# A recommender kernel on one core: the one-hot permutation and the category lookup in float32 instead of bfloat16 parts, with another order of the last two chunks of a group

## The edit

The keys and side features are kept as one float32 array (`moving`) and permuted by one float32 product per block, where there were three bfloat16 products; `pick`, `hot` and the category table are float32 too, and the steps that made the bfloat16 parts are gone from ScalarE and VectorE. The rank lookup is fifteen fused instructions (compare, multiply and sum) instead of one wide product and one wide reduction. The counting row (`count_ps`) lies in another PSUM bank, and the next `pick` is written after the logits of the group are added. The first chunk's layer for the clamped row no longer waits for `pick`; the permutation does. The chunk before a group's last finishes its scores before it transposes the last chunk; the last chunk finishes its scores and its sum before the next group's first chunk is copied, and for the last group that next chunk is left out. A group has at least 6 chunks instead of 5.

```diff
-MIN_CHUNKS = DEPTH + 1
+MIN_CHUNKS = DEPTH + 2
...
-        v3 = sb("v3", [P, G1, SW], BF16)
+        moving = sb("moving", [P, G1, VW])
...
-        pick = sb("pick", [P, G1, P], BF16)
+        pick = sb("pick", [P, G1, P])
...
-        tab_parts = sb("tab_parts", [P, NV + 1, 3 * CD], BF16)
-        tab_rest = sb("tab_rest", [P, 2, NV + 1, CD])
-        hot = sb("hot", [P, NV + 1, P], BF16)
-        cd_T = sb("cd_T", [3 * CD, P])
+        hot = sb("hot", [P, NV + 1, P])
...
-        count_ps = psM0[:, 2 * P:3 * P]
+        count_ps = psM1[:, 2 * P:3 * P]
...
-            sp.dma_start(side_nat[:, :, :], grouped(a["side"])).then_inc(side_loaded, 16)
+            sp.dma_start(side_all[:, 1, :], grouped(a["side"])[:, 0, :]).then_inc(side_loaded, 16)
+            sp.dma_start(moving[:, :, L:VW], grouped(a["side"])[:, 1:G, :]).then_inc(side_loaded, 16)
...
+            act.activation(count_ps, iota, ACT.Copy).then_inc(counted, 1)
...
-                act.wait_ge(z_ready, 3 * k - 2)
-                act.activation(z_nat[:, part, :], part_y[:, :, :], ACT.Relu, bias=c_span, scale=-1.0
+                act.wait_ge(z_ready, 2 * k - 1)
+                act.activation(moving[:, part, 0:L], part_y[:, :, :], ACT.Relu, bias=c_span, scale=-1.0
                                ).then_inc(z_ready, 1)
-                act.wait_ge(z_ready, 3 * k - 1)
-                act.activation(v1[:, part, 0:L], z_nat[:, part, :], ACT.Copy).then_inc(z_ready, 1)
...
-            copy_rows(0, 0)
             act.wait_ge(bias_done, 1)
-            act.activation(count_ps, iota, ACT.Copy)
...
-            act.activation(tab_parts[:, :, 0:CD], tab, ACT.Copy).then_inc(tab_step, 1)
-            for k in range(1, 3):
-                act.wait_ge(tab_rested, k)
-                act.activation(tab_parts[:, :, k * CD:(k + 1) * CD], tab_rest[:, k - 1, :, :], ACT.Copy
-                               ).then_inc(tab_step, 1)
...
+                next_rows(t)
+                weigh(t)
                 if kind == 0:
                     act.wait_ge(perm_done, g + 1)
                     act.activation(moved[:, :], psV[:, 0:W], ACT.Copy)
...
+            def chunk_before_last(t):
+
+                first_layer(t)
+                second_layer(t)
+                weigh(t)
+                next_copy(t)
+                next_hist(t)
+                next_rows(t)
+
+            def last_chunk_of(g, t):
+
+                first_layer(t)
+                second_layer(t)
+                weigh(t)
+                with act.If(g < G - 1):
+                    next_copy(t)
+                    next_hist(t)
+                    keep_item(g + 1)
+                    next_rows(t)
...
-                chunk(g, act.snap(before + last_chunk), 4, last=True)
+                chunk_before_last(act.snap(before + one_before))
+                last_chunk_of(g, act.snap(before + (one_before + 1)))
...
             def permute(g):
 
+                pe.wait_ge(pick_ready, g + 1)
                 pe.wait_ge(moved_ready, g + 1)
                 for k in range(G1):
-                    pe.matmul(psV[:, 0:VW], pick[:, k, :], v1[:, k, :], start=(k == 0), stop=False,
-                              skip_group_check=True)
-                    pe.matmul(psV[:, 0:VW], pick[:, k, :], v2[:, k, :], start=False, stop=False,
-                              skip_group_check=True)
-                    ins = pe.matmul(psV[:, L:VW], pick[:, k, :], v3[:, k, :], start=False, stop=(k == G1 - 1),
-                                    skip_group_check=True)
+                    ins = pe.matmul(psV[:, 0:VW], pick[:, k, :], moving[:, k, :], start=(k == 0), stop=(k == G1 - 1))
                 ins.then_inc(perm_done, 1)
...
                     pe.wait_ge(m0_ready, slot * 2 + (1 + h))
+                    pe.wait_ge(pick_ready, slot + 1)
                     ins = pe.matmul(psM1[:, 0:P], mw1[:, h, :], m0[:, h * P:(h + 1) * P], start=(h == 0), stop=(h == 1))
...
-                    ins = pe.matmul(psX[0:3 * CD, 2 * P:3 * P], tab_parts[0:rows, k, :], hot[0:rows, k, :],
+                    ins = pe.matmul(psX[0:CD, 2 * P:3 * P], tab[0:rows, k, :], hot[0:rows, k, :],
                                     start=(k == 0), stop=(k == NV))
                 ins.then_inc(cd_done, 1)
...
-                    pe.wait_ge(pick_ready, g + 1)
-                    pe.matmul(psM0[:, 0:P], w_last[:, :], itemT[0:D, bass.ds(g * P, P)], start=True, stop=True
-                              ).then_inc(last_l1, 1)
...
-                pe.wait_ge(copied, t * 2 + (2 * DEPTH + 3))
...
+                if kind == 1:
+                    turn_late(g)
+                if kind == 2:
+                    early(g)
+                add_item(g)
+                scores(t)
                 if kind == 0:
                     pe.wait_ge(last_h2, g + 1)
                     pe.matmul(last_ps, hl2[:, :], w2[0:H2, 0:1], start=True, stop=True).then_inc(last_l3, 1)
-                if last:
-                    turn_item(g + 1)
-                    pe.wait_ge(item_kept, g + 2)
-                    add_item(g + 1)
                 add_hist(t + 1)
                 if kind == 0:
                     permute(g)
...
+            def chunk_before_last(g, t):
+
+                product(t)
+                second_layer(t)
+                add_item(g)
+                scores(t)
+                next_hist(t)
+                add_hist(t + 1)
+
+            def last_chunk_of(g, t):
+
+                product(t)
+                second_layer(t)
+                scores(t)
+                with pe.If(g < G - 1):
+                    next_hist(t)
+                    turn_item(g + 1)
+                    pe.wait_ge(item_kept, g + 2)
+                    add_item(g + 1)
+                    add_hist(t + 1)
...
+            chain(dve.tensor_scalar(plan[:, 64 + G:64 + 2 * G], psM1[0:1, 0:G], -2.0, None, ALU.add))
...
             chain(dve.tensor_scalar(in_group[:, :], in_group[:, :], 0.0, float(SLOTS), ALU.max, ALU.min))
             dve.tensor_tensor(in_group[:, :], in_group[:, :], in_later[:, :], ALU.add).then_inc(slots_ready, 1)
 
-            dve.wait_ge(side_loaded, 16)
-            dve.tensor_tensor(side_nat[:, :, 0:2].rearrange("p g k -> p k g"), key_base[:, :, :], key_far[:, :, :], ALU.add)
-            chain(dve.tensor_copy(side_nat[:, :, S_CAT:S_CAT + 2].rearrange("p g k -> p k g"), row_nat[:, 2:4, :]))
-            dve.tensor_copy(side_all[:, 1, :], side_nat[:, 0, :])
-            rest = side_nat[:, 1:G, :]
-            chain(dve.tensor_copy(v1[:, :, L:VW], rest))
+            dve.wait_ge(side_loaded, 32)
+            dve.tensor_copy(side_all[:, 1, S_CAT:S_CAT + 2].rearrange("p (k o) -> p k o", o=1), row_nat[:, 2:4, 0:1])
+            dve.tensor_copy(moving[:, :, L + S_CAT:L + S_CAT + 2].rearrange("p g k -> p k g"), row_nat[:, 2:4, 1:G])
+            dve.tensor_tensor(moving[:, :, L:W].rearrange("p g k -> p k g"), key_base[:, :, 1:G], key_far[:, :, 1:G],
+                              ALU.add).then_inc(side_ready, 1)
             dve.wait_ge(slots_summed, 1)
             chain(dve.tensor_scalar(slots_of[:, :], psL2[0:1, 0:T], 1.0, None, ALU.max))
             dve.sem_inc(slots_ready, 1)
             dve.wait_ge(pool_zeroed, 1)
             sum_before(0, 0, 1)
             finish(0, sum_of(0), 0)
-            dve.wait_ge(mlp_loaded, 16)
-            rest_of_tab(1)
-            rest_of_tab(2)
-
-            chain(dve.tensor_tensor(side_rest[:, 1:G, :], rest, v1[:, :, L:VW], ALU.subtract))
-            chain(dve.tensor_copy(v2[:, :, L:VW], side_rest[:, 1:G, :]))
-            dve.tensor_tensor(v3[:, :, :], side_rest[:, 1:G, :], v2[:, :, L:VW], ALU.subtract)
-            dve.wait_ge(z_ready, 9)
-            chain(dve.tensor_tensor(v2[:, :, 0:L], z_nat[:, :, :], v1[:, :, 0:L], ALU.subtract))
-
             dve.wait_ge(ranked_done, 1)
-            chain(dve.tensor_tensor(
-                found[:, :, :], same[:, :, :],
-                psV[:, 0:W + 1].rearrange("p (o c) -> p o c", o=1).broadcast_to([P, G1, W + 1]), ALU.mult))
-            chain(dve.tensor_reduce(rank0[:, :], found[:, :, :], AX.X, ALU.add))
+            for g in range(G1):
+                ins = dve.scalar_tensor_tensor(out=found[:, g, :], in0=levels, scalar=level[:, g + 1:g + 2],
+                                               in1=psV[:, 0:W + 1], op0=ALU.is_equal, op1=ALU.mult,
+                                               accum_out=rank0[:, g:g + 1])
+            chain(ins)
             chain(dve.tensor_tensor(rank_down[:, :], rank0[:, :], tie_n[:, :], ALU.add))
             chain(dve.tensor_scalar(rank[:, :], rank_down[:, :], -1.0, G1 * P / 2.0 - 1.0, ALU.mult, ALU.add))
 
...
                 find_ids(g)
                 spread(g)
                 dve.wait_ge(rank_step, g + 1)
-                dve.wait_ge(m0_ready, g * 2 + 2)
+                gather_logits(g)
                 pick_group()
-                gather_logits(g)
 
                 chunks = dve.snap(last_chunk + 1)
```

(118 more changed lines are left out.)

38 lines of the change are left out of this document (13 added, 25 removed).

## The computation

```python
u_emb, i_emb = user_W[user_id], item_W[item_id]
c_emb, d_emb = cat_W[item_category], dur_W[item_dur_bkt]
hist = hist_W[history_seq]
tb = jnp.broadcast_to(i_emb[:, None, :], hist.shape)
feat = jnp.concatenate([hist, tb, hist * tb, hist - tb], axis=-1)
h = jax.nn.relu(feat @ aW0 + ab0)
h = jax.nn.relu(h @ aW1 + ab1)
scores = (h @ aW2 + ab2)[..., 0]
scores = jnp.where(history_seq == 0, -1e9, scores)
pooled = jnp.einsum('bl,bld->bd', jax.nn.softmax(scores, axis=-1), hist)
x = jnp.concatenate([u_emb, i_emb, c_emb, d_emb, user_dense, item_dense, pooled], axis=-1)
h = jax.nn.relu(x @ mW0 + mb0)
h = jax.nn.relu(h @ mW1 + mb1)
return jax.nn.sigmoid((h @ mW2 + mb2)[..., 0])
```

## The kernel as it stood

| what | value |
|---|---|
| median of 3 runs | 1057.76 us (1055.51 to 1059.99) |
| the profiled execution | 1057.73 us, span 1055.8 us, mean granted TensorE clock 0.841 |
| TensorE busy | 753.4 us (71%) |
| VectorE busy | 674.5 us (64%) |
| ScalarE busy | 406.2 us (38%) |
| GpSimd busy | 764.7 us (72%) |

### One profiled run, no edit

How to read it: one execution, slowest core, us unless ns; L and a number is a source line. 1 busy time by engine, 2 the same in 40 slices (tenths; PEclk the granted TensorE clock), 3 DMA queues, 4 the chain that set the end, 5 groups by cost and what they waited for, 6 DMA issues and landing times.

```text
span 1055.8 us, 17052 instructions
## 1 busy us (share of the span) xinstructions
PE 753.4 (71%) x3417; PEld 422.5 (40%) x3418; DVE 674.5 (64%) x2067; ACT 406.2 (38%) x913; POOL 764.7 (72%) x810
## 2 busy tenths in 40 slices
PE   4367787868787887776676877677777674777665
PEld 2144343535343544443343434334344342434433
DVE  7767667676767676657475676757667474664543
ACT  6323544444443433333333444333434243333333
POOL 5756677777777777777777777777777777777770
PEclk9668997989797868888886898888889798877887
DMA  4116211111111111111111111111111111111121
GB/s 147 26 20 22 26 27 27 26 27 26 27 27 27 27 27 27 27 27 26 27 27 26 27 27 27 27 27 27 27 27 27 26 27 27 27 26 27 27 25 3
DMA packets 42615, 30.37 MB, mean 29 GB/s; under 512 B 28704, under 2 KB 28848, under 8 KB 42608
## 3 DMA queue, kind: packets, MB, share of 16 engines
q0 software_dynamic: 25728, 26.40, 15.5%
q1 hardware_dynamic: 16880, 3.90, 1.7%
HBM read 29.79 MB, written 0.01 MB: 28 GB/s over the span
## 4 chain that ended last, share of the span: by engine, by line
POOL 36%; issue 19%; PE 4%; POOLq 3%; DMA 1%; ACT 1%; DVE 1%; ACTq 0%; DVEq 0%; SPq 0%
POOL hist_in L439 36%; POOLq L454 2%; DMA hist_in<-in_table,idx 1%; PE psL L677 1%; PE psL L682 1%; PE psT L665 1%; PE psL L755 1%; ACT hist_pe L510 0%; POOLq L459 0%; PE psS L784 0%; POOLq L452 0%; ACT rows_x L516 0%; PE psX L672 0%; POOLq L456 0%; DMA idx<-rows_all 0%
## 5 line engine op out<-in xcount | busy, mean ns | idle before, releaser
L439 POOL DMA_INDIRECT hist_in<-in_table,idx x804 | 763.4, 950 | 263.9 <-issue 242.0
L677 PE MATMUL psL<-itemT,aw 128*128 (+1 forms) x216 | 150.8, 789 | 9.6 <-ACT itemT L521 9.6
L665 PE MATMUL psT<-cst,hist_pe 128*128 128x128 f32 x432 | 82.6, 322 | 88.9 <-ACT hist_pe L510 88.7
L978 DVE TENSOR_TENSOR pT<-psT,itemT 128x512 f32<-128x512 f32 x108 | 74.7, 692 | 109.2 <-ACT hT L571 78.7
L682 PE MATMUL psL<-hT,aw 128*128 128x512 f32 x216 | 142.9, 749 | 0.0
L992 DVE TENSOR_REDUCE rows_x<-prod 128x585 f32 (+1 forms) x108 | 129.5, 1199 | 17.0 <-DVE prod L987 14.7
L755 PE MATMUL psL<-pT,aw 128*128 128x512 f32 x214 | 129.1, 689 | 7.8 <-DVE pT L978 5.5
L763 PE MATMUL psL<-h,aw 128*64 128x256 f32 x428 | 74.5, 429 | 75.7 <-ACT h L556 75.5
L556 ACT ACTIVATE h<-psL,aw 128x512 f32<-128x512 f32 x107 | 73.5, 687 | 140.8 <-PE psL L755 140.3
L987 DVE TENSOR_TENSOR prod<-rows_x,psS 128x585 f32<-128x585 f32 x108 | 82.8, 766 | 65.7 <-ACT psS L549 36.7
L549 ACT ACTIVATE psS<-score,neg_max 128x9 f32<-128x9 f32 x107 | 29.1, 272 | 201.8 <-DVE neg_max L1109 201.8
(11 more groups left out here) (210 smaller groups left out, 1042.7 us busy)
## 6 DMA issues: line engine op xcount, KB each, us to landing
hist_in<-in_table,idx POOLq DMA_INDIRECT x804, 2.4
idx<-rows_all SPq DMA_DIRECT2D x108, 4.0 KB
hist_nat<-in_history SPq DMA_DIRECT2D x3, 500.0 KB, 6.0
mw<-in_mlp SPq DMA_DIRECT2D x1, 658.5 KB, 7.4
aw<-in_attention SPq DMA_DIRECT2D x1, 420.5 KB, 7.4
cst<-in_consts SPq DMA_DIRECT2D x1, 348.5 KB, 3.1
side_nat<-in_side SPq DMA_DIRECT2D x1, 272.0 KB, 6.7
first<-in_first SPq DMA_DIRECT2D x1, 132.0 KB, 2.3
```

Of the source, the lines that this page charges most:

```text
L439: pool.indirect_dma_start(out=hist_in[:, p, j, :], out_offset=None, in_=a["table"], in_offset=bass.IndirectOffsetOnAxis(ap=idx[p][:, j:j + ...
L665: ins = pe.transpose(psT[:, q * P:(q + 1) * P], hist_pe[:, q * P:(q + 1) * P], ident)
L677: pe.matmul(psL1[:, :].rearrange("p (q n) -> p q n", q=PAIRS), w_item, item, start=True, stop=False)
L978: dve.tensor_tensor(pT[:, :].rearrange("p (q n) -> p q n", q=PAIRS), psT[:, :].rearrange("p (q n) -> p q n", q=PAIRS), item, ALU.mult).the ...
```

## Timing with the edit

New time over old: 1.0813, so slower.

The changed kernel takes 1144.71 us (median of 4 runs, 1139.39 to 1145.15) against 1057.38 us before: a ratio of 1.0813, with a 95% interval of 1.0773 to 1.0852. It is some 87 us slower. The profiled execution has a span of 1142.7 us; its mean granted TensorE clock is 0.847, as before (0.841).

A forecast was written before the change was run, and what follows sets the result against it. The prediction took GpSimd's gathers to bound the kernel's middle, the float32 permutation being just absorbed by TensorE's waits. Gains of 6 + 3 + 5 = 14 us from 1057.38 us gave 1044 us, between 1035 and 1055 us.

The forecast's parts named there:

- The new order of the last chunks adds room: In each group's last chunks: the new order was counted as extra room for the longer float32 permutation, with no size given.
- GpSimd bounds the middle of this kernel: Middle: gathers take 763.4 us, issue 242.0, other waits only 21.9, so faster TensorE or VectorE gains only at start and end.
- The float32 permutation: In each group: fifteen float32 products take 9.1 us against 3.5, 5.6 us more, just taken up by TensorE's 5.5 us waits.
- The 3.5 us for the old products: In each group: the old permutation's time, taken as 55.4 us over 16 groups.
- The way to the other side: Per group: permutation, lookup and later pick exceed the slack by 2 us, compute bounds, near 1076 us; slower had chance 0.09.
- The start: Before the first gather: without bfloat16 parts and TensorE's wait for the pick, 6 us go; early groups' waits give 3 us.
- the 9 us counted for the start: Start and early groups: 6 us before the first gather plus 3 us of the other early waits.
- The end: After the last softmax: 5 us gained, 3 us from unread work and some 2 us from finishing scores before transposes.
- The 3 us for what nobody reads: At the end: next item, transpose and two unread layers hold TensorE until 1048.2 us; about 3 us of these 6 gained.
- the 2 us for the scores: At the end: finishing scores before transposes gives some 2 us more.

The follow-up runs named there:

- run 76: Not a run label: "over the run 76 more packets" counts instruction packets, 81 in the changed kernel (1144.71 us) against 5 in the kernel before.

## Afterwards

### Why the prediction was wrong

The prediction was 1044 us, a small gain on 1057.38; the kernel takes 1144.71.

The main cause is the new order of the last two chunks of a group. With it alone in the kernel before, the time rose by 44 us to 1099.26 us (ratio 1.0403, 1.0375 to 1.0432); with it alone taken back out of the changed kernel, the time fell from 1144.71 to 1053.17 us (ratio to before 0.9973, 0.9956 to 0.9991). The four cases together:

| | order of before | new order |
|---|---|---|
| bfloat16 parts | 1055 to 1058 us | 1099.26 us |
| float32 and the rest of the change | 1053.17 us | 1144.71 us |

What failed, and what held:

- **"The new order of the last chunks adds room": wrong in sign.** This was the step that decided. The prediction took finishing a chunk's scores before the next chunk's copy and transposes for a gain. The old order is an overlap: the copy of the next chunk starts 0.6 us after a chunk's first ReLU and its transposes and products run while the softmax is computed. Finishing the scores first puts both chains in series: from the second to last chunk's ReLU to the last one's it takes 9.84 us instead of 5.06. Behind the idle stretch that this makes, TensorE's granted clock stands at 0.50 to 0.52, and two products take 2.07 and 1.91 us instead of 1.10 and 1.02. At the group's end the sum and its scaling now stand ahead of the next group's item, and 11.2 us became 15.58; with these two alone moved back behind the item and the sorting steps the stretch took 11.71 us, but the whole kernel still 1140.43 us (ratio to before 1.0793, 1.0742 to 1.0844), as the first chunk of the next group then took 13.96 us instead of 11.59.
- **"GpSimd bounds the middle of this kernel": held only as long as compute stayed below the gathers.** The prediction set only the permutation against this bound, and put nothing for the new order. The slack was small: 5.5 us per group of waits for landed chunks. The last two chunks took 9.2 us more per group (7.2 us with the new order alone in the kernel before), so the bound changed sides: ScalarE's 89.5 us of waits for landed chunks vanished, and GpSimd's waits besides issue grew from 21.9 to 115.5 us.
- **The float32 permutation: the danger was seen, its size was not right, and it was not the cause.** Forecast were 9.1 us for fifteen products, 5.6 us more than before. They take 6.1 us (97.7 us busy over 16 groups); the forecast scaled the mean of a product over both levels of the clock, and the granted clock behind a group's first ReLU is 1.00. The 3.5 us for the old products came out by luck: the 55.4 us behind it are the row of one of three products per block, but as the three overlap, all of them together took 3.5 us too (138.88 to 142.41 us in the second group). The chunk that carries the permutation and the one after it take 3.3 us more (11.59 and 7.26 us against 9.11 and 6.49). In the old order the gathers cover that: 1053.17 us. Only once the new order has made compute the bound does it show; the rest of the change then adds 45 us to the 1099 us. How this divides between permutation, lookup and pick was not tried. Per group the changed kernel is longer than the one with the order alone in the permutation's two stretches (3.2 us), at the group's end (15.58 against 14.03 us) and, by 0.4 us, in the second to last chunk; it is shorter by 2.0 us in chunks 2 and 3. The group's end goes with the clock: in both kernels it takes some 14.0 us where TensorE's granted clock is 0.63 or 0.64, and 15.4 to 15.6 us where it is 0.50 to 0.52.
- **The way to the other side was named, with the wrong lever.** The prediction's own rival, a group whose compute outgrows its gathers, is what happened; but it asked for permutation, lookup and pick to outgrow the slack, put 1076 us on it, and gave it less than one chance in ten. The order was counted as relief in it.
- **The start: right in mechanism, but the gain did not last.** The wide bfloat16 step and the gather's wait of 6.44 us are gone; the first pick starts 7.8 us earlier, and the second group's first ReLU comes at 130.7 instead of 134.3 us. In the first 130 us GpSimd waits 3.0 us for ScalarE where it waited 14.3. Even with the old order put back, where these waits were 3.8 us, it then waited 10.6 us for row numbers in the groups that follow, and the kernel was only 0.3% faster than before: of the 9 us counted for the start, some 3 us came even then.
- **The end: right in direction, too large in size.** Forecast were 5 us. From the last chunk's first ReLU to the final sigmoid it takes 13.08 us instead of 14.68: 1.6 us less. The 3 us for what nobody reads came (from the end of the last maximum of the scores to the final copy of the MLP's input 3.9 us instead of 6.9), the 2 us for the scores did not (from that ReLU to that maximum 3.5 us in both kernels), and the MLP behind takes 1.4 us more. The forecast did not count that its products would run at the lower clock (granted 0.50 instead of 1.00): the group of four float32 products of the second MLP layer takes 1.22 us where it took 0.75.
- **Not foreseen: VectorE's longer program reloads at the top of its loop.** At the top of its group loop VectorE idled 7.0 us per group on average instead of 2.4, with 81 instruction packets instead of 5. It looked like 75 us, nearly the whole loss, and was none of it: with the program shortened (one loop for the last sorting steps, and the wide rank lookup again) so that the idle time was 2.8 us and the packets 5, the kernel took 1144.87 us (ratio 1.0845, 1.0827 to 1.0863). The float32 permutation held TensorE until 10.7 us after the group's first ReLU in any case.

### What to carry to other kernels

When a loop hides one item's long chain behind the next item's copies and products, an order that finishes the first sooner can lengthen the loop: compare the distance from one item's first step to the next one's, not the time to an item's own end. Where one engine seems to bound a kernel, read how much slack the others have per round (the waits for what it delivers) and sum everything that a change puts in series against it before any gain is counted. An idle stretch on an engine is a suspect and not a cause until it has been removed; here 75 us of it were hidden and its removal gave nothing.

### What the runs showed of the hardware

- In the kernels with the longer VectorE programs, the jump back to the top of VectorE's loop reloaded instructions and cost about 4.9 us each time (idle 7.4 against 2.5 us; over the run 76 more packets of 8 KB on the queue that loads instructions). As built, the program of 472 instructions reloaded, and those of 433 to 443 did not; of two with 446 one did (the changed kernel with its sorting steps written as loops) and one did not (the new order alone in the kernel before, its first two sorting steps written out). The one that did has the fused rank lookup, whose multiply-and-sum instructions show as two each in the trace, so a count as built is no sharp limit.
- A VectorE loop over two sorting steps in place of the two steps written out put 0.7 us on VectorE per group; with it the kernel with the new order alone took 1112.03 us against 1099.26.
- The same stretch of work at a group's end took some 14.0 us at a granted TensorE clock of 0.63 or 0.64 and 15.4 to 15.6 us at 0.50 to 0.52, in the changed kernel as in the one with the new order alone.
